# Start of a fused four-layer graph kernel: first input load, key weight split, identity wait and ScalarE table load reordered

**Trace summary.** The page is one execution under the profiler, slowest core; times in us unless marked ns, Lnnn a source line. Parts: engine busy times, 40 slices in busy tenths (PEclk is TensorE's granted clock), DMA queues, the critical chain, the costliest instruction groups (busy, mean ns, idle before and its releaser), DMA issues.

```text
span 1133.6 us, 30878 instructions
## 1 busy us (share of the span) xinstructions
PE 1088.5 (96%) x11120; PEld 913.1 (81%) x11120; DVE 896.8 (79%) x2247; ACT 583.3 (51%) x1266; POOL 604.4 (53%) x748
## 2 busy tenths in 40 slices
PE   4899999999999999999999999999999999999875
PEld 3778888798888888888888888888888887988654
DVE  5786887878788787878878788787878878787865
ACT  2546474545647455464645547464554745456231
POOL 2429365482836638284664827457383654828251
PEclk9999999999999999999999999999999999999897
DMA  8000002020010202001020100202010020101000
GB/s 247 26 29 23 27 2 71 2 71 0 23 47 0 70 0 66 3 21 49 0 70 0 47 23 7 63 0 70 0 46 23 0 70 0 52 1 30 1 25 19
DMA packets 53327, 37.47 MB, mean 33 GB/s; under 512 B 28380, under 2 KB 48164, under 8 KB 53284
## 3 DMA queue, kind: packets, MB, share of 16 engines
q1 hardware_dynamic: 51588, 35.18, 10.3%
q10 hardware_dynamic: 1696, 1.71, 0.6%
HBM read 28.49 MB, written 8.39 MB: 33 GB/s over the span
## 4 chain that ended last, share of the span: by engine, by line
PE 93%; DVE 3%; ACT 2%; POOL 1%; DMA 1%; issue 1%; SPq 0%; POOLq 0%; DVEq 0%; ACTq 0%
PE bank L1057 23%; PE bank L1059 22%; PE bank L1058 22%; PE bank L1162 3%; PE bank L1127 3%; PE bank L1240 3%; PE bank L1329 3%; PE bank L1191 3%; PE bank L1294 2%; PE bank L1140 2%; PE bank L1319 2%; PE bank L1257 1%; PE bank L1117 1%; PE bank L1213 1%; DMA ident<-in_ident_c 1%; PE bank L1286 1%
## 5 line engine op out<-in xcount | busy, mean ns | idle before, releaser
L485 POOL TENSOR_SCALAR var<-mv 128x2 f32<-128x2 f32 x128 | 28.8, 225 | 238.5 <-DVE mv L811 238.5
L619 ACT ACTIVATE v<-bank 64x256 f32<-64x256 f32 x256 | 96.6, 378 | 42.8 <-PE bank L1059 40.5
L558 POOL TENSOR_TENSOR prob<-prob,srec 128x512 f32<-128x512 f32 x64 | 67.0, 1046 | 90.3 <-DVE srec L863 90.3
L488 POOL TENSOR_TENSOR rstd<-var,negh 128x2 f32<-128x2 f32 x128 | 95.5, 746 | 10.7
L807 DVE BATCH_NORM_STATS2 stats<-x 128x6 f32<-128x256 f32 x256 | 96.4, 419 | 4.4
L607 ACT ACTIVATE qT<-bank 128x512 f32<-128x512 f32 x64 | 38.1, 596 | 118.7 <-PE bank L1059 118.7
L563 POOL TENSOR_TENSOR prob<-prob,mix 128x512 f32<-128x512 f32 x64 | 88.7, 1386 | 6.0 <-POOL prob L558 1.9
L818 DVE TENSOR_SCALAR x<-x,mv,rstd 128x256 f32<-128x256 f32 x256 | 88.9, 409 | 3.3 <-POOL rstd L488 2.8
L495 POOL TENSOR_TENSOR bhT<-hT,be 128x512 f32<-128x512 f32 x16 | 16.6, 1040 | 127.3 <-PE bank L1200 127.3
L1057 PE MATMUL bank<-w_hi,hT_hi 128*128 128x258 f32 x256 | 75.8, 296 | 1.8 <-DVE hT_lo L951 0.9
L1057 PE MATMUL bank<-wo_hi,oT_hi 128*128 128x256 f32 x256 | 74.2, 290 | 0.5 <-DVE oT_lo L740 0.4
(11 more groups left out here) (195 smaller groups left out, 3658.6 us busy)
## 6 DMA issues: line engine op xcount, KB each, us to landing
xTin<-in_x_t SPq DMA_DIRECT2D x32, 256.0 KB, 2.8
xin<-in_x SPq DMA_DIRECT2D x16, 512.0 KB, 3.7
out_x<-x SPq DMA_DIRECT2D x32, 256.0 KB
adjA<-in_adj SPq DMA_DIRECT2D x16, 128.0 KB, 2.2
adjB<-in_adj_t SPq DMA_DIRECT2D x32, 64.0 KB, 3.1
adjC<-in_adj_t SPq DMA_DIRECT2D x32, 64.0 KB, 2.3
r<-in_wqkv ACTq DMA_DIRECT2D x2, 512.0 KB, 4.7
x<-in_wqkv SPq DMA_DIRECT2D x1, 512.0 KB, 10.1
```

The lines of the kernel that those rows point to most:

```text
L488: pool.tensor_tensor(rstd[layer][:, lo:hi], var[layer][:, lo:hi], negh[:, lo:hi], ALU.pow).then_inc(SEM[f"rstd{n}"], 1)
L558: pool.tensor_tensor(rows_of(u), rows_of(u), srec[:, k, :].rearrange("p (h a) -> p h a", a=1) .broadcast_to([P, 2 * HP, N]), ALU.mult).the ...
L619: ins = act.activation(v[e * N:(e + 1) * N, i, gr, :, :], src[gr * N:(gr + 1) * N, e], ACT.Copy)
```

**Timings so far.**

| | before |
|---|---|
| time, median of 3 | 1135.57 us |
| time of the profiled execution | 1135.35 us |
| its span | 1133.6 us |
| PE busy | 1088.5 us (96%) |
| DVE / ACT / POOL busy | 896.8 / 583.3 / 604.4 us |
| PE in the chain that ended last | 93% |
| granted TensorE clock, mean | 0.987 |
| ScalarE's queue issues its first load | 0.74 us |
| DMA traffic, 2 to 12 us of the span | 234 to 348 GB/s |
| DMA traffic, 12 to 14 us | 189 GB/s |

**Task.**

```python
def reference(x, adj, nodemask, ...):
    # L0: 8-head attention, plus 0.33 * adj + 0.33 * exp(-adj) on the weights, then W_out
    # L1: relu(W @ concat(x, adj @ x / degree))
    # L2: two hypergraph convolutions 256 -> 512 -> 256 with relu and a layer norm between
    # L3: sigmoid gate by degree, similarity sigmoid(xg Wqk) weighted by adj, relu
    x = _layernorm(x + _L0_gnn_ref(x, nodemask, adj, adj, L0_gnn_W_qkv, L0_gnn_W_out, L0_gnn_b_out), axis=-1)
    x = _layernorm(x + _L1_gnn_ref(x, adj, L1_gnn_W), axis=-1)
    x = _layernorm(x + _L2_gnn_ref(x, adj, L2_gnn_W1, ...), axis=-1)
    x = _layernorm(x + _L3_gnn_ref(x, adj, L3_gnn_Wqk, ...), axis=-1)
    return x
```

**Modification.** SyncE's first load of xT no longer waits for the memsets. The memset of `negh`, which the warming activation reads, moves to the front of GpSimd's list, and that activation, with the table load of ScalarE, moves ahead of ScalarE's eight bias loads. VectorE splits the key weight first, then makes group 0's low part of xT (GpSimd did that before), and waits for `early_in` only after both. TensorE's own wait for `early_in` stays.

```diff
             def load(n, a, b):
                 if n is not None:
-                    sp.wait_ge(*count("xT_lo", n, 2, 1))
+                    if not isinstance(n, int) or n > 0:
+                        sp.wait_ge(*count("xT_lo", n, 2, 1))
...
                     if isinstance(b, int) and b == 0:
-                        sp.wait_ge(zero_ready, 2)
+                        sp.wait_ge(zero_ready, 3)
...
         def _(pool):
+            pool.memset(negh[:, :], -0.5).then_inc(zero_ready, 1)
             pool.memset(masks[:, :], 0).then_inc(masks_zero, 1)
...
-            pool.memset(negh[:, :], -0.5).then_inc(zero_ready, 1)
...
             def split_low(g, i):
+                if isinstance(g, int) and g == 0:
+                    return
                 for c in range(C):
...
             for i, w in ((1, raw_k), (0, raw_q)):
                 act.dma_start(w, wqkv[i].rearrange("(c k) n -> k c n", k=P)).then_inc(qkv_in[i], 16)
+            act.wait_ge(zero_ready, 1)
+            act.activation(warm[:, :], negh[:, :], ACT.Exp)
             act.dma_start(gam[:, :], gamma_c).then_inc(bias_in, 16)
...
             act.wait_ge(zero_ready, 5)
-            act.activation(warm[:, :], negh[:, :], ACT.Exp)
...
-            dve.wait_ge(early_in, 16 * 2)
...
+            def split_low(g):
+                for c in range(C):
+                    dve.wait_ge(*count("xT_hi", g, c + 1))
+                    dve.tensor_tensor(xT[1][:, c, :], xTin[:, c, :], xT[0][:, c, :].bitcast(F32),
+                                      ALU.subtract).then_inc(SEM["xT_lo"], 1)
...
             for k, (pair, src) in ((1, (wk, raw_k)), (0, (wq, raw_q)), (2, (wv, raw_v))):
                 dve.wait_ge(qkv_in[k], 16)
                 split_weight(pair, src)
+                if k == 1:
+                    split_low(0)
+                    dve.wait_ge(early_in, 16 * 2)
```

**Effect.** Change in run time: -0.30%.

The changed kernel takes 1131.29 us (median of 11 runs, 1130.03 to 1134.59), the kernel before 1134.79 us (11 runs, 1133.85 to 1135.82). The ratio is 0.9970, with a 95% interval of 0.9962 to 0.9978: 0.30% faster, 3.5 us between the medians.

What follows compares the result with a forecast made beforehand. The prediction took TensorE's first matmul, at 14.07 us, to set the end. Starting it 4.0 us earlier, with 3.7 us net lasting, was to give 1131.9 us, range 1130.6 to 1134.2.

Steps and rivals of the forecast that it cites:

- the time follows the first matmul: TensorE, 93% of the chain that ended last, hardly idles once begun, so its first matmul at 14.07 us counts.
- memsets, the identity and the slow subtraction: Before the first matmul: SyncE's memset wait, identity transfer 3.87 to 11.00, key weight subtraction 2.17 us beside GpSimd's xT_lo.
- The start: TensorE's first matmul was to come at about 10.0 us, 4.0 us earlier than 14.07.
- The path to it: Before the first matmul: xT lands at 7.4, ScalarE's xT_hi runs to 8.6, VectorE's low part ends near 9.9.
- by 9: VectorE's split of the key weight, issued first and landing before xT, was to end by 9 us.
- The transfers' shift: SyncE issues xT 1.73 us earlier; xT lands at 7.4 instead of 9.17, the identity at 9.3 instead of 11.0.
- VectorE's own work: On VectorE before the first matmul, each half of xT's low part was to cost half of 1.22 us.
- TensorE would still wait for the identity: At its start TensorE still waits for the identity, due at 9.3, and begins at about 10.0 us.
- A loss of 0.3 us: At the mask matmuls, mj ends near 21.5, wanted at 22; of 4.0 us gained, 3.7 us net should last.
- The way to a slower end: In the first 55 us VectorE's weight work misses group 0's softmax, TensorE idles at lower clock: 1137 us; slower 0.04.

**Why the prediction was right.**

The kernel became faster because TensorE, which is busy 96% of the span, started its first matmul 4.77 us earlier (14.07 to 9.30 us). In the profiled pair it kept nearly all of that: the second block of matmuls with W_out came 4.38 us earlier and the span ended 5.0 us earlier. The median of all runs fell by 3.5 us, 1134.79 to 1131.29. Four things had stood ahead of it: VectorE's wait for the identity, SyncE's wait for the memsets, GpSimd's slow subtraction and ScalarE's late table load. The first was the largest: with that wait alone put back, the first matmul came 2.72 us later.

**The cause.** It was said that the time follows the first matmul, and that memsets, the identity and the slow subtraction stood in series before it. The runs bear this out part by part. Against the changed kernel, with VectorE waiting for the identity first the matmul came 2.72 us later, with the low part of xT on GpSimd 1.31 us, with SyncE waiting for the memsets 1.28 us, with the table load late 0.49 us. These add up to 5.80 us, more than 4.77, because the parts hide behind one another: with VectorE waiting for the identity until 8.61, for instance, ScalarE's high part of xT was done at 7.73, so that a later table load would cost less there than its 0.49 us. With SyncE's wait alone dropped from the kernel before, the first matmul moved by only 1.29 us.

**The sum.** The start was put at 10.0 us, 4.0 us earlier; it was 9.30. The path to it was said to run through xT, which was to land at 7.4 with ScalarE's high part done at 8.6 and VectorE's low part behind that. It ran through the key weight instead, which landed at 5.87: VectorE had it split at 7.8, where "by 9" was said, and its low part of xT followed without a pause, up to 9.05. The transfers' shift was also taken too small. It was put at the 1.73 us by which they are issued earlier, with xT at 7.4 and the identity at 9.3. xT was there at 6.67 and the identity at 8.50 in the kernel before with SyncE's wait alone dropped, each 2.5 us earlier than before. Not all of that is the earlier issue: with SyncE's wait put back into the changed kernel, the loads were issued when they are in the kernel before, and yet xT was there at 8.28 and not 9.17, the identity at 10.54 and not 11.00. VectorE's own work was sized well: the split 0.69 and 1.23 us, the two halves of xT_lo 1.29 us together, against 1.22 us foreseen.

**What ends the wait.** It was said that TensorE would still wait for the identity and start just after xT_lo. The latter ended it, at 9.30, and VectorE, which waits for the identity behind xT_lo, went on at 8.96 without standing for it. The identity ended TensorE's wait only where SyncE waited for the memsets (10.58).

**What is given back.** A loss of 0.3 us was allowed for, through mj, a product of the masks that VectorE makes for TensorE's mask matmuls, said to end near 21.5 just in time. This step failed: mj ended at 19.64, 1.7 us before the mask matmuls, since GpSimd's addition of the bias to x no longer overlapped it. The gain does shrink, from 4.77 us at the first matmul to 4.26 at the attention output and 4.38 at the second block with W_out, but the chain that ended last puts it down to something else: the load of w1, layer 2's first weight, which VectorE must split before group 0's softmax. Its issue stood at 15.56 us before and 15.45 after, although SyncE was ready for the loads ahead of it 3.8 us earlier, because issuing the two mask loads took 3.67 us instead of 0.63 and that of the adjacency 1.08 instead of 0.40. So VectorE, which before reached w1 only at 23.14, after it had landed, now stood 2.01 us for it, until 21.65, and its copy then took 1.70 us instead of 0.68 beside GpSimd's addition. With the w1 load moved ahead of the other loads, the whole 4.94 us of that kernel's earlier start was still there at the attention output (4.94) and at the second W_out block (4.95). This rests on one profile of each kernel.

**The clash of VectorE and GpSimd.** VectorE's subtraction took 2.17 us beside GpSimd's and 1.23 alone, and GpSimd's two subtractions for xT took 2.93 to 3.97 us beside VectorE and 2.50 for later groups. The Trainium skill, "SBUF — State Buffer", section "SBUF: two separate sides", says that the two share a pair of ports, which one of them holds for a whole instruction while the other is blocked, where VectorE's operation is in a two-port mode, or has two SBUF inputs while GpSimd's reads SBUF. The trace agrees in direction: with the low part of xT on GpSimd both engines were slow, and with it on VectorE neither was. That a port is the cause was not isolated here.

**The time.** The forecast of 1131.9 us was 0.6 us above the median of 1131.29, and that it came so near is in part luck: the start came 0.7 us earlier than was said, while the median kept 1.3 us less than the start's gain and not 0.3 us less. The profiled pair differs by 4.95 us and the medians by 3.5. The changed kernel's runs spread over 4.6 us (1130.03 to 1134.59), those of before over 2.0. One experiment's profile shows how an execution can lose over a microsecond after the start: with the table load late, the granted clock of TensorE was 0.89 instead of 0.94 from 30 to 60 us. Whether that accounts for the gap between 4.4 us at the second W_out block and 3.5 us in the median was not shown. So it stays open also whether the table load's move brings anything to the whole: with it alone undone, the kernel took 1130.51 us, 0.9961 of before (0.9950 to 0.9973), against 0.9970 (0.9962 to 0.9978) with it.

The way to a slower end that was named, VectorE's weight work missing the softmax and costing more than was won, occurred in kind, through w1, at 0.4 to 0.5 us, and did not outweigh the gain.

**What to carry to other kernels.**

Where one engine is busy nearly all of the span, microseconds ahead of its first instruction are worth most of their size (here 4.77 us at the first matmul, 3.5 in the median). List what each engine waits for at the start, and remove every wait on something it doesn't read: the last one standing decides, and one removal alone can look small (1.29 us of 4.77 here for the loads alone). Size each part by its effect on the first instruction in the trace when the kernel's own runs spread wider than the part. Then look for the first load whose issue did not move with the rest: it is where the gain can leak.

**What the runs showed of the hardware that was not expected.**

- SyncE's two issues of the 4 KB mask loads took 3.67 us when they came at 10.00 us, and 0.63 us at 13.84 (3.68 us from 10.48, 2.51 from 10.64, 3.25 from 11.31, 0.79 from 12.51, 1.33 from 12.72 and 1.32 from 13.47 in other kernels). The issue instruction itself was slow while loads issued earlier on that queue were still under way; what it waits for is not shown.
- The key weight, issued at 0.74 us on ScalarE's queue, was there at 4.99 us where SyncE's xT load was issued at 2.47, and at 5.28 to 5.89 in four kernels where that load was issued at 0.74 too. That the two queues' loads slow each other is a reading of this that no run isolates. With xT issued at 0.74 it was there at 6.43 to 6.67, with xT issued at 2.47 at 8.28 in one kernel and 9.17 in another: the same issue time does not give the same landing.
- A VectorE copy of 128x1024 with one input took 1.70 us instead of 0.68 while GpSimd's addition ran (20.40 to 22.79), and the small mask product 2.62 instead of 0.48 (20.38 to 22.93). Each ended shortly behind the addition, at 23.35 and 23.21.
- ScalarE's table load took 1.28 us at each of its places. The Trainium skill, "ScalarE: Activation LUTs", section "What ACT_TABLE_LOAD costs", gives about 1283 ns for it, and the trace agrees.
- The first matmuls of 512 columns started 0.43 us apart, 7 to 11 of them depending on the execution, and 0.23 us apart after that, though the profile's granted clock reads 1.00 from the start. Each at the slower pace takes 0.20 us more, so that four more or fewer of them shift what follows by an estimated 0.8 us.
